# Cross attention with an expert feed-forward on one core: ScalarE issues the transfer of the maxima ahead of expert chunk 7, and two bf16 parts carry the negated maximum in place of three

## The chip, the core and the metric

One core of one Trainium2 chip runs the whole program. The metric is the device time of one execution in microseconds. The kernel before took 842.2 us (median of three runs, 841.02 to 843.84).

## What is computed

For each of 16 items of 256 tokens with 256 features:

```python
x = x + xattn(layernorm(x), ctx, masks)   # 16 query heads, 4 key/value heads, head width 16, rotary positions
x = x + ffn(layernorm(x))
# xattn: softmax(where(mask, q @ k.T / 4, min)) @ v, then @ w_out
# ffn: causal depthwise conv of 3 taps, pointwise pw, silu, residual -> x1
#      router logits -> top 2 of 8 experts -> their softmax rw
#      ye = silu(x1 @ expert_w + expert_b); moe = (sum_e rw_e * ye_e) @ out_w + out_b
#      h = rmsnorm(x1 + moe); h + gelu(h @ down) @ up
```

The softmax subtracts the row's maximum from every score before the exponential. A maximum that is off by a little changes the numerator and the denominator alike.

## The kernel before

Each engine has its own program, written out by hand, with a semaphore for each product. A function `pipeline` (L250) calls the engine's `body(b, p)` for b = -1 to 3, in a loop for b = 4 to 13, in pairs (waits in the loop compare with values in registers), and again written out for b = 14 to 18. A step b works on four items at once: the front (projection, rotation) of item b+1, attention of item b, residual and convolution of item b-1, experts and the end of item b-2. "Block 8" below is step b = 8.

*Scores twice.* Queries and keys are split into bf16 parts and stacked by transfers into q_stack and k_stack (96 rows of products and one mask row). `scores` (L996) computes the scores with queries on partitions, only for `maxima` on VectorE (L753). `scores_T` (L1015) computes them again with keys on partitions, from rows 0 to 99: the last three rows of q_stack hold the negated maximum in three bf16 parts, and those of k_stack hold ones, so the product arrives with the maximum already subtracted and ScalarE's `exp_chunk` (L532) can take the exponential from PSUM.

*The path of the maxima in step b*, in order:

1. VectorE: eight reductions (L753), then four small operations (L903, L904, L906, L907) that write the parts to mx_t, each waiting for the one ahead of it; the last raises m_ready.
2. TensorE: after expert chunk 7, two transposes of mx_t into g_bank[1] (L1177), mT_mm.
3. ScalarE: copy to mT (L632 through the helper at L540), mT_ready. On ScalarE this stands behind `ys_chunk(b, 7)` (L628), the Silu of expert chunk 7.
4. SyncE: the transfer of mT into three rows of q_stack (L364), m_rows_in. On SyncE it stands behind the transfers of the next item's first two terms (L348 to L358) and of xres (L361), and ahead of its third terms (L369, L374).
5. TensorE: `scores_T(b, p, 0)` waits for m_rows_in (L1022); then ScalarE's first exponential.

Meanwhile TensorE does the pointwise product pw (L1185) and the keys of item b+2 (L1073) behind the transposes. ScalarE, behind the copy, does two Silus on pw's result (L638), loads the table for Exp (L641) and waits for the scores. VectorE's combine pairs 2 and 3 (L769, eight operations behind the maxima) sum the experts' results; pair 3 needs chunks 6 and 7. TensorE transposes that sum (L986) between `scores_T` 0 and 1. ScalarE issues transfers itself in step -1 only (L591).

```python
                if M2:
                    ys_chunk(b, 7)
                if A:
                    wait(act, "mT_mm", b + 1)
                    wait(act, "m_rows_in", 16 * b)
                    copy(mT, g_bank[1].bitcast(BF16)[0:3 * NH, 0:T], "mT_ready")
```

Of the kernel before, what the change touches and what calls it, by code (L numbers as in the profile page):

```python
# [10 lines left out]
BF16 = mybir.dt.bfloat16  # L11
U32 = mybir.dt.uint32
U8 = mybir.dt.uint8
ALU = mybir.AluOpType
# [4 lines left out]
B, T, D = 16, 256, 256  # L19
NH, NG, DH = 16, 4, 16  # L20
R = NH // NG
P = 128
NT, NK = T // P, D // P
# [10 lines left out]
MASK_ROW = len(Q_TERMS) * DH  # L34
MAX_ROW = MASK_ROW + 1
S_ROWS = MASK_ROW + 1
ST_ROWS = MAX_ROW + 3
MASKED = -float(2.0 ** 100)

# [19 lines left out]
Q_DMAS, K_DMAS = 2 * len(Q_TERMS) + 1, len(K_TERMS) + 1  # L60
# [15 lines left out]
def build(nc, a, out):  # L76
    ctx = ExitStack()

    def sb(name, shape, dt=F32):
        return ctx.enter_context(nc.sbuf_tensor(name, shape, dt))[:]  # L80
# [7 lines left out]
    with ctx:  # L88
# [74 lines left out]
        v_aug = sb("v_aug", [P, 2, NT, NG, 32])  # L163

        mx = sb("mx", [P, NT, NH])
        mx_r = sb("mx_r", [P, NT, NH])
        mx_t = sb("mx_t", [P, NT, P], BF16)
        mT = sb("mT", [3 * NH, T], BF16)
        probs = carve(2, NG, 2 * T)
        o_sb = carve(2, 2 * T)  # L170
        rec = sb("rec", [P, NT, NH])
# [63 lines left out]
        def wait(eng, name, value):  # L235

            if isinstance(value, int) and value <= 0:
                return
            eng.wait_ge(S[name], value)
# [39 lines left out]
        def _(sp):  # L279
# [53 lines left out]
            def body(b, p):  # L333
                o = 1 - p
                if live(b + 2):
                    load(b + 2, p)
                if live(b - 3):
                    wait(sp, "y_ready", b - 2)
                    sp.dma_start(out[b - 3], y).then_inc(S["out_done"], 16)
                if live(b + 1):  # L340

                    n = b + 1
                    wait(sp, "st_mm", CHUNKS * b)
                    for term, ready in ((0, "t0_ready"), (1, "t1_ready")):
                        wait(sp, ready, n + 1)
                        for at, t in enumerate(K_TERMS):
                            if t == term:
                                sp.dma_start(k_stack[at * DH:(at + 1) * DH, o], qk_t[t][0:64, 2]).then_inc(S["k_stack_in"], 16)  # L348
                        for at, t in enumerate(Q_TERMS):
                            for half in range(2):  # L350
                                if t == term and not (isinstance(n, int) and n == 0 and term > 0):
                                    row = at * DH + half * HALF
                                    sp.dma_start(q_stack[row:row + HALF, o], qk_t[t][:, half]).then_inc(S["q_stack_in"], 16)
                        if term == 0:
                            mask_q = alive_dram[bass.ds(n, 1)].unsqueeze(1).to_broadcast([1, NH, T])
                            mask_k = key_dram[bass.ds(n, 1)].unsqueeze(1).to_broadcast([1, NG, T])
                            sp.dma_start(q_stack[MASK_ROW:MASK_ROW + 1, o], mask_q).then_inc(S["q_stack_in"], 16)
                            sp.dma_start(k_stack[MASK_ROW:MASK_ROW + 1, o], mask_k).then_inc(S["k_stack_in"], 16)  # L358
                if live(b):
                    wait(sp, "x1_ready", b)  # L360
                    sp.dma_start(xres, a["x_tok"][b]).then_inc(S["xres_in"], 16)  # L361

                    wait(sp, "mT_ready", b + 1)
                    sp.dma_start(q_stack[MAX_ROW:MAX_ROW + 3, p], mT).then_inc(S["m_rows_in"], 16)  # L364
                if live(b + 1):
                    wait(sp, "t2_ready", n + 1)
                    for at, t in enumerate(K_TERMS):
                        if t == 2:
                            sp.dma_start(k_stack[at * DH:(at + 1) * DH, o], qk_t[t][0:64, 2]).then_inc(S["k_stack_in"], 16)  # L369
                    for at, t in enumerate(Q_TERMS):  # L370
                        for half in range(2):
                            if t == 2 and not (isinstance(n, int) and n == 0):
                                row = at * DH + half * HALF
                                sp.dma_start(q_stack[row:row + HALF, o], qk_t[t][:, half]).then_inc(S["q_stack_in"], 16)  # L374
                if isinstance(b, int) and b == -1:
                    bias_stack()
# [139 lines left out]
        def _(act):  # L516
# [7 lines left out]
            def ys_chunk(b, e):  # L524
                m = b - 2
                wait(act, "ex_mm", CHUNKS * m + e + 1)

                wait(act, "comb_step", 16 * m + max(0, 4 * ((e - 4) // 2) + 4))
                s.activation(ys[:, e % 4].rearrange("p a d -> p (a d)"), e_bank[e % 2],  # L529
                             ACT.Silu).then_inc(S["ys_ready"], 1)  # L530
# [8 lines left out]
            def copy(dst, src, done):  # L539
                s.activation(dst, src, ACT.Copy).then_inc(S[done], 1)  # L540
# [10 lines left out]
            def body(b, p):  # L551
# [70 lines left out]
                if M1:  # L622
# [1 line left out]
                    wait(act, "pw_mm", m1)  # L624
                    wait(act, "cv_lo_ready", m1)
                    copy(flat(cv_hi), flat(cv), "cv_hi_ready")
                if M2:
                    ys_chunk(b, 7)  # L628
                if A:
                    wait(act, "mT_mm", b + 1)  # L630
                    wait(act, "m_rows_in", 16 * b)
                    copy(mT, g_bank[1].bitcast(BF16)[0:3 * NH, 0:T], "mT_ready")  # L632
                if M1:
                    if isinstance(b, int) and b == 1:
                        act.wait_ge(S["small_in"], 80)
# [65 lines left out]
        def _(dve):  # L701
# [7 lines left out]
            def link(ins, name, value):  # L709

                ins.then_inc(S[name], 1)
                dve.wait_ge(S[name], value)
# [34 lines left out]
            def maxima(b, c):  # L747
                q, g = c // NG, c % NG
                wait(dve, "s_mm", CHUNKS * b + c + 1)
                if c == 0:  # L750
                    wait(dve, "m_step", 3 * b)
                    wait(dve, "m_ready", b)
                v.tensor_reduce(mx[:, q, R * g:R * g + R], sc[(c + 1) % 2].rearrange("p (r n) -> p r n", r=R),  # L753
                                axis=AX.X, op=ALU.max).then_inc(S["max_ready"], 1)
# [60 lines left out]
            def body(b, p):  # L815
# [80 lines left out]
                if A:  # L896
                    maxima(b, 5)
                    maxima(b, 6)
                    maxima(b, 7)

                    wait(dve, "max_ready", CHUNKS * (b + 1))
                    wait(dve, "mT_mm", b)
                    link(v.tensor_scalar(mx_t[:, :, 0:NH], mx, -1.0, None, ALU.mult), "m_step", 3 * b + 1)  # L903
                    link(v.scalar_tensor_tensor(mx_r, mx, -1.0, mx_t[:, :, 0:NH], ALU.mult, ALU.subtract),  # L904
                         "m_step", 3 * b + 2)
                    link(v.tensor_copy(mx_t[:, :, NH:2 * NH], mx_r), "m_step", 3 * b + 3)  # L906
                    v.tensor_tensor(mx_t[:, :, 2 * NH:3 * NH], mx_r, mx_t[:, :, NH:2 * NH],  # L907
                                    ALU.subtract).then_inc(S["m_ready"], 1)
                if M2:
                    combine(b, p, 2)  # L910
                    combine(b, p, 3)
# [395 lines left out]
```

## Time and profile before

| | |
|---|---|
| median of the runs | 842.2 us (841.02 to 843.84) |
| profiled execution | 836.9 us, span 835.1 us |
| TensorE matmuls busy | 687.9 us, 82% of the span |
| VectorE, ScalarE, GpSimd busy | 506.6, 456.2, 258.8 us |
| mean granted TensorE clock | 0.932 of full speed |
| one step in the middle | some 45.6 us |

The busy shares are averages over the whole span; no engine is busy all the time, and the steps are long chains across engines. The chain view follows the end of the program back from wait to wait. A wait for several semaphores is put down to the one that came last. The time of a transfer in the chain is from its issue to its landing.

### The profile page before, as it was taken

To read this page: it belongs to the slowest core of one execution; us is meant where nothing else is said; L and a number is where in the kernel's file an instruction comes from. 1 tells how busy PE (TensorE), PEld (TensorE's weight loads), DVE (VectorE), ACT (ScalarE), POOL (GpSimd) and SP (SyncE) were. 2 spreads that over 40 slices of the span, in tenths; PEclk is the share of its full clock that TensorE was granted. 3 is DMA by queue.
4 is the path that set the end of the run, shared out by engine and by line. 5 is a ranking of instruction groups with operands and counts; after the bars stand their busy time and mean duration, and the time that the engine had idled before them with its cause. 6 is when DMAs were issued, how large, how long until landed. Compare 5 with 4: busy or idle time off the path is not lost.

```text
span 835.1 us, 13839 instructions
## 1 busy us (share of the span) xinstructions
PE 687.9 (82%) x4226; PEld 476.2 (57%) x4226; DVE 506.6 (61%) x1092; ACT 456.2 (55%) x727; POOL 258.8 (31%) x435
## 2 busy tenths in 40 slices
PE   3447589998979898999889798979889997978684
PEld 2312446574756575666657575656656574655553
DVE  5354738476767758574757576675847475653431
ACT  1314264756566565657565665656574656565432
POOL 4220232423325142414243241424152423212211
PEclk9558589999999999999999999999999999999886
DMA  6540313131221213131312212131313031000000
GB/s 180 122 95 18 53 35 53 35 56 45 39 63 31 43 42 52 33 65 34 63 36 44 55 32 49 36 48 46 53 33 65 9 54 22 27 2 13 0 13 13
DMA packets 49074, 37.76 MB, mean 45 GB/s; under 512 B 7856, under 2 KB 40016, under 8 KB 48912
## 3 DMA queue, kind: packets, MB, share of 16 engines
q1 hardware_dynamic: 48224, 36.95, 20.6%
q10 hardware_dynamic: 816, 0.39, 0.4%
q8 instruction: 17, 0.28, 0.1%
q14 instruction: 17, 0.14, 0.1%
HBM read 16.98 MB, written 4.21 MB: 25 GB/s over the span
## 4 chain that ended last, share of the span: by engine, by line
PE 45%; issue 15%; DVE 12%; POOL 11%; ACT 8%; DMA 5%; SPq 2%; ACTq 1%; POOLq 1%; DVEq 0%
PE e L975 8%; PE e L977 7%; PE e L976 7%; DVE mx L753 5%; DMA q_stack<-mT 4%; PE sc L1010 4%; PE e L980 4%; PE sc L1027 3%; PE g L1042 3%; DVE work L894 2%; ACT work L536 2%; POOL work L507 2%; POOL hot L498 2%; PE g L986 2%; PE e L1210 2%
## 5 line engine op out<-in xcount | busy, mean ns | idle before, releaser
L753 DVE TENSOR_REDUCE mx<-sc 128x4 f32<-128x1024 f32 x128 | 152.9, 1218 | 20.1 <-PE sc L1010 19.8
L529 ACT ACTIVATE work<-e 128x512 f32<-128x512 f32 x128 | 74.5, 594 | 109.5 <-PE e L980 109.5
L536 ACT ACTIVATE work<-sc 128x1024 f32<-128x1024 f32 x128 | 124.2, 1027 | 16.1 <-PE sc L1027 15.8
L975 PE MATMUL e<-w_hi,u_hi 128*128 128x512 f32 x256 | 113.2, 442 | 0.0
L1010 PE MATMUL sc<-k_stack,q_stack 97*128 97x256 bf16 x512 | 79.3, 285 | 35.8 <-DVE mx L753 35.7
L977 PE MATMUL e<-w_hi,u_lo 128*128 128x512 f32 x256 | 103.6, 405 | 0.0
L976 PE MATMUL e<-w_lo,u_hi 128*128 128x512 f32 x256 | 102.9, 402 | 0.0
L769 DVE SCALAR_TENSOR_TENSOR work<-work,rw 128x256 f32<-128x256 f32 x224 | 93.8, 482 | 12.1 <-ACT work L529 6.9
L1027 PE MATMUL sc<-q_stack,k_stack 100*128 100x512 bf16 x256 | 72.1, 396 | 31.9 <-DMA q_stack<-mT 20.8
L1010 PEld LDWEIGHTS sc<-k_stack,q_stack 97*128 97x128 bf16 x512 | 49.9, 102 | 56.9 <-DVE mx L753 43.2
L1042 PE MATMUL g<-work,v_aug 128*32 128x512 f32 x512 | 69.9, 618 | 2.9 <-ACT work L536 2.8
L745 DVE TENSOR_TENSOR hT_lo<-e,hT_hi 128x512 fp32r<-128x512 f32 x32 | 22.1, 692 | 81.8 <-ACT hT_hi L540 81.8
L980 PE MATMUL e<-bias_rows,ones_b 128*128 128x512 bf16 (+1 forms) x192 | 70.2, 365 | 0.0
L1027 PEld LDWEIGHTS sc<-q_stack,k_stack 100*128 100x128 bf16 x256 | 20.0, 99 | 80.1 <-ACT work L536 41.2
L459 POOL TENSOR_TENSOR cv_lo<-work,cv_hi 128x512 fp32r<-128x512 f32 x16 | 20.7, 1295 | 131.5 <-ACT cv_hi L540 131.5
L977 PEld LDWEIGHTS e<-w_hi,u_lo 128*128 128x128 f32 x256 | 49.3, 193 | 11.3
L976 PEld LDWEIGHTS e<-w_lo,u_hi 128*128 128x128 f32 x256 | 49.7, 194 | 6.3
L975 PEld LDWEIGHTS e<-w_hi,u_hi 128*128 128x128 f32 x256 | 49.3, 192 | 6.8
L925 DVE SCALAR_TENSOR_TENSOR work<-e,rstd,norm_w 128x256 f32<-128x256 f32 x32 | 14.0, 480 | 60.2 <-POOL rstd L477 60.2
L464 POOL TENSOR_TENSOR work<-z,work 128x512 f32<-128x512 f32 x16 | 21.7, 1355 | 84.7 <-ACT work L638 84.7
L540 ACT ACTIVATE onT_hi<-g 128x512 fp32r<-128x512 f32 x16 | 9.6, 598 | 59.2 <-PE g L986 59.2
L980 PEld LDWEIGHTS e<-bias_rows,ones_b 128*128 128x128 bf16 x192 | 19.0, 99 | 38.2 <-issue 36.6
(180 smaller groups left out, 1590.3 us busy)
## 6 DMA issues: line engine op xcount, KB each, us to landing
q_stack<-qk_t SPq DMA_DIRECT2D x186, 64.0 KB
xin<-in_x_tok SPq DMA_DIRECT2D x16, 256.0 KB, 3.0
ctxin<-in_ctx_T SPq DMA_DIRECT2D x16, 256.0 KB, 3.0
xres<-in_x_tok SPq DMA_DIRECT2D x16, 256.0 KB, 3.9
out_y<-work SPq DMA_DIRECT2D x16, 256.0 KB, 2.0
k_stack<-qk_t SPq DMA_DIRECT2D x96, 32.0 KB
work<-in_w_experts SPq DMA_DIRECT2D x1, 2048.0 KB, 9.5
rope_q<-in_rope_q SPq DMA_DIRECT2D x1, 512.0 KB, 4.5
```

Of the source, the lines that this page charges most:

```text
L529: s.activation(ys[:, e % 4].rearrange("p a d -> p (a d)"), e_bank[e % 2], ACT.Silu).then_inc(S["ys_ready"], 1)
L536: s.activation(probs[:, r % 2, 2 * (c % 2):2 * (c % 2) + 2].rearrange("p g n -> p (g n)"), sc[c % 2], ACT.Exp).then_inc(S["exp_ready"], 1)
L745: v.tensor_tensor(flat(dst), src, flat(hi).bitcast(F32), ALU.subtract).then_inc(S[done], 1)
L753: v.tensor_reduce(mx[:, q, R * g:R * g + R], sc[(c + 1) % 2].rearrange("p (r n) -> p r n", r=R), axis=AX.X, op=ALU.max).then_inc(S["max_re ...
L769: v.scalar_tensor_tensor(acc[:, q], src, weight, acc[:, q], ALU.mult, ALU.add).then_inc(S["comb_step"], 1)
L975: t.matmul(dst, l_hi, r_hi, start=start, stop=False)
L976: t.matmul(dst, l_hi, r_lo, start=False, stop=False)
L977: return t.matmul(dst, l_lo, r_hi, start=False, stop=stop)
L980: return t.matmul(dst, ones_b, bias_rows[:, at:at + n], start=False, stop=stop)
L1010: last = t.matmul(sc[(c + 1) % 2][:, r * T:(r + 1) * T], q_stack[0:S_ROWS, p, R * g + r, q * P:(q + 1) * P], k_stack[0:S_ROWS, p, g], star ...
L1027: last = t.matmul(sc[c % 2][:, i * 512:(i + 1) * 512], k_stack[0:ST_ROWS, p, g, kt * P:(kt + 1) * P], q_stack[0:ST_ROWS, p, R * g + 2 * ha ...
L1042: last = t.matmul(g_bank[half][32 * g:32 * g + 32], v_aug[:, p, kt, g], probs[:, r % 2, g], start=(kt == 0), stop=(kt == NT - 1))
```

## The change

Three edits. `MAX_TERMS = 2`: the stack has two rows for the maximum, mT has 32 rows of 256 elements and not 48, and VectorE writes the second part straight into mx_t; the third part and the tile mx_r go. The transfer of mT goes from SyncE to ScalarE, right behind the copy. Copy and transfer stand ahead of `ys_chunk(b, 7)`. The issue on ScalarE also waits for q_stack_in of this item and for the copy's own semaphore.

```diff
--- before.py
+++ after.py
@@ -34,7 +34,8 @@
 MASK_ROW = len(Q_TERMS) * DH
 MAX_ROW = MASK_ROW + 1
 S_ROWS = MASK_ROW + 1
-ST_ROWS = MAX_ROW + 3
+MAX_TERMS = 2
+ST_ROWS = MAX_ROW + MAX_TERMS
 MASKED = -float(2.0 ** 100)
 
 
@@ -163,9 +164,8 @@
         v_aug = sb("v_aug", [P, 2, NT, NG, 32])
 
         mx = sb("mx", [P, NT, NH])
-        mx_r = sb("mx_r", [P, NT, NH])
         mx_t = sb("mx_t", [P, NT, P], BF16)
-        mT = sb("mT", [3 * NH, T], BF16)
+        mT = sb("mT", [MAX_TERMS * NH, T], BF16)
         probs = carve(2, NG, 2 * T)
         o_sb = carve(2, 2 * T)
         rec = sb("rec", [P, NT, NH])
@@ -359,9 +359,6 @@
                 if live(b):
                     wait(sp, "x1_ready", b)
                     sp.dma_start(xres, a["x_tok"][b]).then_inc(S["xres_in"], 16)
-
-                    wait(sp, "mT_ready", b + 1)
-                    sp.dma_start(q_stack[MAX_ROW:MAX_ROW + 3, p], mT).then_inc(S["m_rows_in"], 16)
                 if live(b + 1):
                     wait(sp, "t2_ready", n + 1)
                     for at, t in enumerate(K_TERMS):
@@ -624,12 +621,15 @@
                     wait(act, "pw_mm", m1)
                     wait(act, "cv_lo_ready", m1)
                     copy(flat(cv_hi), flat(cv), "cv_hi_ready")
-                if M2:
-                    ys_chunk(b, 7)
                 if A:
                     wait(act, "mT_mm", b + 1)
                     wait(act, "m_rows_in", 16 * b)
-                    copy(mT, g_bank[1].bitcast(BF16)[0:3 * NH, 0:T], "mT_ready")
+                    copy(mT, g_bank[1].bitcast(BF16)[0:MAX_TERMS * NH, 0:T], "mT_ready")
+                    wait(act, "q_stack_in", 16 * Q_DMAS * (b + 1))
+                    wait(act, "mT_ready", b + 1)
+                    s.dma_start(q_stack[MAX_ROW:MAX_ROW + MAX_TERMS, p], mT).then_inc(S["m_rows_in"], 16)
+                if M2:
+                    ys_chunk(b, 7)
                 if M1:
                     if isinstance(b, int) and b == 1:
                         act.wait_ge(S["small_in"], 80)
@@ -748,7 +748,7 @@
                 q, g = c // NG, c % NG
                 wait(dve, "s_mm", CHUNKS * b + c + 1)
                 if c == 0:
-                    wait(dve, "m_step", 3 * b)
+                    wait(dve, "m_step", b)
                     wait(dve, "m_ready", b)
                 v.tensor_reduce(mx[:, q, R * g:R * g + R], sc[(c + 1) % 2].rearrange("p (r n) -> p r n", r=R),
                                 axis=AX.X, op=ALU.max).then_inc(S["max_ready"], 1)
@@ -900,12 +900,9 @@
 
                     wait(dve, "max_ready", CHUNKS * (b + 1))
                     wait(dve, "mT_mm", b)
-                    link(v.tensor_scalar(mx_t[:, :, 0:NH], mx, -1.0, None, ALU.mult), "m_step", 3 * b + 1)
-                    link(v.scalar_tensor_tensor(mx_r, mx, -1.0, mx_t[:, :, 0:NH], ALU.mult, ALU.subtract),
-                         "m_step", 3 * b + 2)
-                    link(v.tensor_copy(mx_t[:, :, NH:2 * NH], mx_r), "m_step", 3 * b + 3)
-                    v.tensor_tensor(mx_t[:, :, 2 * NH:3 * NH], mx_r, mx_t[:, :, NH:2 * NH],
-                                    ALU.subtract).then_inc(S["m_ready"], 1)
+                    link(v.tensor_scalar(mx_t[:, :, 0:NH], mx, -1.0, None, ALU.mult), "m_step", b + 1)
+                    v.scalar_tensor_tensor(mx_t[:, :, NH:2 * NH], mx, -1.0, mx_t[:, :, 0:NH], ALU.mult,
+                                           ALU.subtract).then_inc(S["m_ready"], 1)
                 if M2:
                     combine(b, p, 2)
                     combine(b, p, 3)
```

Places where the order moves. ScalarE in the loop, from the high part of cv to the Exp table. The names: work<-e is expert chunk 7 (L529, after the change L526), work<-g,pw_b the Silus on pw. Before:

```order
L540 ACTIVATE cv_hi<-work 128x512 [waits cv_lo_ready,pw_mm,conv_step]
L239 REGISTER_ALU
L529 ACTIVATE work<-e 128x512 [waits comb_step,ex_mm]
L239 REGISTER_ALU [waits mT_mm]
L540 ACTIVATE mT<-g 48x256 [waits m_rows_in]
L638 ACTIVATE work<-g,pw_b 128x256 [waits pw_mm]
L638 ACTIVATE work<-g,pw_b 128x256
L641 ACT_TABLE_LOAD
```

and now:

```order
L537 ACTIVATE cv_hi<-work 128x512 [waits cv_lo_ready,pw_mm,conv_step]
L239 REGISTER_ALU [waits mT_mm]
L537 ACTIVATE mT<-g 32x256 [waits m_rows_in]
L630 DMA q_stack<-mT 2x16x256 [waits mT_ready,q_stack_in]
L239 REGISTER_ALU
L526 ACTIVATE work<-e 128x512 [waits comb_step,ex_mm]
L638 ACTIVATE work<-g,pw_b 128x256 [waits pw_mm]
L638 ACTIVATE work<-g,pw_b 128x256
L641 ACT_TABLE_LOAD
```

Chunk 7 has come to stand behind the copy and an issue, with the register instruction for its wait between.

VectorE in the loop, from the last maximum's parts to the first combine (work<-work,rw). Before:

```order
L903 TENSOR_SCALAR mx_t<-mx 128x2x16 [waits mT_mm,max_ready]
L904 SCALAR_TENSOR_TENSOR mx_r<-mx,mx_t 128x32 [waits m_step]
L906 CAST mx_t<-mx_r 128x2x16 [waits m_step]
L907 TENSOR_TENSOR mx_t<-mx_r,mx_t 128x2x16 [waits m_step]
L769 SCALAR_TENSOR_TENSOR work<-work,rw 128x256 [waits comb_step,ys_ready]
```

and now:

```order
L903 TENSOR_SCALAR mx_t<-mx 128x2x16 [waits mT_mm,max_ready]
L904 SCALAR_TENSOR_TENSOR mx_t<-mx,mx_t 128x2x16 [waits m_step]
L769 SCALAR_TENSOR_TENSOR work<-work,rw 128x256 [waits comb_step,ys_ready]
```

Two operations, each with a wait for the one ahead, are gone.

SyncE in the loop, from the second terms of the next item's stacks. Before:

```order
L348 DMA k_stack<-qk_t 16x4x256
L353 DMA q_stack<-qk_t 8x16x256 x4
L361 DMA xres<-in_x_tok 128x512 [waits x1_ready]
L364 DMA q_stack<-mT 3x16x256 [waits mT_ready]
L369 DMA k_stack<-qk_t 16x4x256 [waits t2_ready]
L374 DMA q_stack<-qk_t 8x16x256 x2
```

and now:

```order
L348 DMA k_stack<-qk_t 16x4x256
L353 DMA q_stack<-qk_t 8x16x256 x4
L361 DMA xres<-in_x_tok 128x512 [waits x1_ready]
L366 DMA k_stack<-qk_t 16x4x256 [waits t2_ready]
L371 DMA q_stack<-qk_t 8x16x256 x2
```

The issue between xres and the third terms has left SyncE.

## Rows read from the trace of the kernel before

**Rows 1.** The page, part 4: the chain's shares by line.

```profile
PE e L975 8%; PE e L977 7%; PE e L976 7%; DVE mx L753 5%; DMA q_stack<-mT 4%; PE sc L1010 4%; PE e L980 4%; PE sc L1027 3%; PE g L1042 3%; DVE work L894 2%; ACT work L536 2%; POOL work L507 2%; POOL hot L498 2%; PE g L986 2%; PE e L1210 2%
```

**Rows 2.** List of waits: engine, line, waited for; us in total, times, longest us.

```profile
PE sc L1027 <- DMA q_stack<-mT: 20.8, 15, 6.6
...
ACT mT L540 <- PE g L1177: 15.8, 11, 5.8
```

**Rows 3.** Timeline, block 8, VectorE: start us, us, instruction, idle before.

```profile
420.13 0.19 DVE L904 SCALAR_TENSOR_TENSOR mx_r<-mx,mx_t 128x32 f32<-128x32 f32 x1
...
420.76 3.25 DVE L769 SCALAR_TENSOR_TENSOR work<-work,rw 128x256 f32<-128x256 f32 x8
```

**Rows 4.** Timeline, block 8, TensorE.

```profile
420.81 0.28 PE L1177 MATMUL g<-ident_b,mx_t 128*128 128x128 bf16 x2 [0.91 <-DVE mx_t L907]
...
425.28 0.60 PE L986 MATMUL e<-ident,work 128*128 128x128 f32 x4
```

**Rows 5.** Timeline, block 8, ScalarE.

```profile
419.94 0.60 ACT L529 ACTIVATE work<-e 128x512 f32<-128x512 f32 x1 [2.80 <-PE e L980]
421.22 0.38 ACT L540 ACTIVATE mT<-g 48x256 bf16<-48x256 bf16 x1 [0.68 <-PE g L1177]
422.62 0.84 ACT L638 ACTIVATE work<-g,pw_b 128x256 f32<-128x256 f32 x2 [1.02 <-PE g L977]
423.48 1.28 ACT L641 ACT_TABLE_LOAD   x1
```

**Rows 6.** Chain of waits in block 8, in order of time: start us, us, what.

```profile
421.14 0.04 ACTq L239
...
421.62 2.74 DMA q_stack<-mT
...
424.41 0.62 PE sc L1027 x2
...
425.13 0.06 ACT work L536
```

**Rows 7.** Single lines: DMA issues; duration ns min/median/max, first and last start us.

```profile
L591 ACTq DMA_DIRECT2D q_stack<-qk_t x6: 624/691/1543, 25.9 to 30.3; - x6
...
L353 SPq DMA_DIRECT2D q_stack<-qk_t x156: 608/609/1085, 25.3 to 686.8; - x156
...
L364 SPq DMA_DIRECT2D q_stack<-mT x16: 764/778/802, 57.8 to 739.2; - x16
```

**Rows 8.** Timeline, block 0, SyncE's issues.

```profile
53.70 3.53 SPq L353 DMA_DIRECT2D q_stack<-qk_t  x4
57.27 0.45 SPq L361 DMA_DIRECT2D xres<-in_x_tok  x1
```

**Rows 9.** Chain of waits in block 0.

```profile
57.77 3.97 DMA q_stack<-mT
```

**Rows 10.** DMA view, 421.0 to 424.6 us: packets of one transfer of the maxima.

```profile
DMA packets 51, 0.02 MB, mean 7 GB/s; under 512 B 3, under 2 KB 51, under 8 KB 51
```

**Rows 11.** Timeline, block 7, ScalarE, where TensorE was slowed.

```profile
375.14 0.60 ACT L529 ACTIVATE work<-e 128x512 f32<-128x512 f32 x1 [3.71 <-PE e L980]
375.64 0.36 ACT L540 ACTIVATE mT<-g 48x256 bf16<-48x256 bf16 x1
377.48 0.84 ACT L638 ACTIVATE work<-g,pw_b 128x256 f32<-128x256 f32 x2 [1.48 <-PE g L977]
378.34 1.28 ACT L641 ACT_TABLE_LOAD   x1
379.63 1.94 ACT L536 ACTIVATE work<-sc 128x1024 f32<-128x1024 f32 x2
```

**Rows 12.** Chain of waits in block 7: the transposes.

```profile
375.11 0.40 PE g L1177 x2
```

**Rows 13.** Timeline, block 1, ScalarE.

```profile
105.53 1.28 ACT L638 ACT_TABLE_LOAD   x1 [2.33 <-PE g L977]
```

**Rows 14.** Timeline, block 0, ScalarE.

```profile
53.46 0.38 ACT L540 ACTIVATE mT<-g 48x256 bf16<-48x256 bf16 x1 [5.79 <-PE g L1177]
```

## Prediction, made before the change was run

> **What bounds the kernel.** I read the page's chain first. TensorE's matmuls carry it, with one transfer beside them: the move of the negated maxima into q_stack is 4% of the chain [rows 1]. The list of waits then says where: TensorE stood idle 20.8 us in 15 waits for that transfer, and ScalarE waited for the transposes of L1177 in only 11 of the 16 steps [rows 2]; in the other five its own work stood in front. All of this lies at one place of each step, between the last maximum and the first exponential, so I read block 8 there on four engines.
>
> Block 8 (it stands for nine alike: 3, 4, 6, 8, 9, 11, 12, 14, 15): four small VectorE operations follow the last maximum [rows 3], then the transposes, 420.81 to 421.09, for which TensorE had stood idle 0.91 us [rows 4], the copy mT, 421.22 to 421.60 [rows 5], then a transfer that takes 2.79 us from SyncE's issue at 421.62 to the scores at 424.41, and the first exponential at 425.13 [rows 6]. Beside this chain ScalarE has its own: Silu of expert chunk 7 at 419.94, the two Silus on pw from 422.62, the table load from 423.48 to 424.76 [rows 5]. So the exponential waited for the transfer, yet ScalarE was only 0.37 us from being the bound itself. That 0.37 us is the most that a faster transfer alone could give here.
>
> **The change, part by part.**
>
> *Two VectorE operations fewer.* The step from the second operation to the combine behind the fourth is 420.13 to 420.76; with the pair L906 and L907 gone, the maxima are ready at 420.32 in place of 420.75: 0.43 us earlier [rows 3]. TensorE waited for just that [rows 4], so the transposes, the pw matmuls behind them and both Silus on pw may start 0.43 us earlier too. This moves ScalarE's chain as well as the transfer.
>
> *The copy and the transfer ahead of chunk 7, on ScalarE.* SyncE issued within 0.02 us of the copy's end, so a change of queue alone gives nothing in a steady step. What it costs: an engine is held while it issues. ScalarE's six transfers at the start held it 624, 691 (median) and up to 1543 ns each, where SyncE took 609 for the like [rows 7]; SyncE's own 16 issues of mT took 764 to 802 ns, median 778 [rows 7]. I take 0.78 us. Queued behind it are chunk 7's Silu (0.60 us) and all that follows it on ScalarE.
>
> Block 8 written out anew: copy 420.79 to 421.17; issue 421.19 to 421.97; chunk 7 from about 422.10 to 422.70. (In the loop, ScalarE's register instructions ahead of a wait show as 0.04 us with gaps around them, some 0.1 us together, as at 421.14 [rows 6]; after an issue nothing hides them.) The Silus on pw could start at 422.19 but start at 422.70, end at 423.56, and the table load ends at 424.85. The transfer lands at 421.19 + 2.79 = 423.98, which allows an exponential at 424.70. ScalarE is later: 424.85 against 425.13, a gain of 0.28 us; without register gaps it is 0.38, and three of the nine lie outside the loop. I take 0.3 us times nine = **2.7 us**. The bounds: 0.43 us if ScalarE isn't held, nothing if its hold is 0.3 us longer than I take.
>
> *Fewer rows.* A third of the 24 KB goes. One such transfer is 51 packets, three of them under 512 B [rows 10], so 48 rows and three small writes. I cost this at nothing: in the nine steps ScalarE, not the transfer, is last after the change, so only block 0 could win by a shorter landing, at most a third of the 2.0 us between the end of an issue and its landing [rows 6, 7], 0.7 us. The Trainium skill, "DMA: Bandwidth & Descriptors", section "Why a DMA increments its semaphore by 16 and not by 1", says that such a transfer uses as many engines as divide the slowest dimension of both sides: 3 for 3 and 48, then 2 for 2 and 32, so 16 rows on each engine both times. The three small writes agree with it. By that rule block 0 wins nothing by the fewer rows either, and the sum stands; going by bytes it would be up to 0.7 us more.
>
> *The five other steps* (2, 5, 7, 10, 13). TensorE was slowed there and chunk 7 ran later. In block 7 the transposes ended at 375.51 [rows 12], the copy waited behind chunk 7 until 375.64, and the exponential at 379.63 followed straight on ScalarE's table load, not on the transfer; the Silus on pw started at 377.48, when pw was done [rows 11]. Anew: copy 375.56 to 375.92, issue to 376.72, chunk 7 to about 377.4, Silus at 377.48 as before: no gain. The other four gain between nothing and 0.27 us by the same working. Five times 0.1 = **0.5 us**.
>
> *Block 1.* No chunk 7; the Silu table load at 105.53 waits for pw [rows 13], which comes 0.43 us earlier: **0.4 us**.
>
> *Block 0.* Here the queue matters. The copy was done at 53.84 [rows 14], but SyncE still had four transfers of the next item's queries from 53.70 to 57.23 and xres at 57.27 [rows 8]; it issued the maxima at 57.77 and they landed 3.97 us later, at 61.74 [rows 9]. On ScalarE the copy ends at 53.41, the issue starts at 53.43. Landing: 2.79 us as in a steady step, 56.22, or 3.97 us as here plus a hold of 1543 in place of 780 ns, 58.16. I take 57.0, between them, as SyncE's transfers occupy the same engines but the 256 KB of xres no longer stand ahead: 61.74 - 57.0 = **4.7 us**; bounds 3.6 and 5.5. Nothing else of the step is late: ScalarE has only a table load before its exponential.
>
> *Moved waits.* SyncE no longer waits for mT before the third terms of the next item, but those wait for GpSimd's subtraction, which comes later than mT, so in steady steps nothing moves. ScalarE's wait for q_stack_in has long been met, as the scores needed the same rows. Chunk 7 now ends at 422.70 in place of 420.54, and VectorE's last four combines need it: the first four run 420.32 to 421.95, the last four 422.70 to 424.33, and TensorE took the sum at 425.28 before, some 424.8 then [rows 3, 4]. That cover is 0.5 us; the exponentials between cover more before the next operation on ScalarE would be late.
>
> The sum: 4.7 + 0.4 + 2.7 + 0.5 = **8.3 us**. The profiled execution took 836.9 us (span 835.1), which is 5.3 under the median; I expect it at 828.6, and the median at 842.2 - 8.3 = **833.9 us**.
>
> **Rivals.**
> - *The hold eats the steady gain.* If ScalarE's issue takes 0.3 us more than I take, the nine give nothing, as would the five; block 0 and 1 are left, less a little: 4.8 us, 837.4. For: the 691 ns median is 82 over SyncE's 609, on which 0.78 may grow. Against: 0.78 already includes what this shape costs over those.
> - *Held long in every step: slower.* The place is ScalarE between copy and chunk 7, in 14 steps. At 1543 ns block 8's exponential comes at 425.6 (0.5 later), block 7's at 380.4 (0.7 later): +4.5 + 3.7, less 3.9 for block 0 and 0.4 for block 1: 3.9 slower, 846.1. It turns from gain to loss at about 1.28 us per issue. Against: nobody else issues at that time in a steady step, and the median of the six was 691 ns [rows 7].
>
> **How the numbers follow.** My forecast (gains of 6.5 to 11) 0.7; the eaten steady gain 0.15; hidden 0.1; long holds 0.05. A measurement of this kernel tells about 0.3% (2.5 us) from no change. Faster 0.85, same 0.1, slower 0.05. Range: the bounds of block 0 (3.6 to 5.5) with 0 to 5.4 for the rest (0.43 times nine, four times 0.27, 0.4) gives 831.3 to 838.6; a landing shorter by up to 0.7 us in block 0 takes the low end to 830.6. The other cases lie inside, or beyond the high end with some 0.15 of the chance.
>
> **What would show it.** In the profile after: ScalarE's issue near 0.78 us; in block 8's like the exponential directly behind the table load, with no wait for the scores, and chunk 7 directly behind the issue; 34 packets per transfer; in block 0 an issue some 4 us sooner after the last maximum. TensorE's 20.8 us of waiting for the transfer should fall by some 5 us, mostly from block 0. It is wrong if the issue is above 1.1 us, if the exponential still waits for the transfer, or if block 0's landing takes over 4.5 us.

## The result: slower by 2.5%

The changed kernel takes 860.9 us (859.34 to 865.38, four runs) against 841.6 us (836.46 to 843.84) of the kernel before: a ratio of 1.0247, 95% interval 1.0186 to 1.0308. The forecast was 833.9 us, with a range up to 838.6. The profiled execution took 859.3 us; span against span the two differ by 22.4 us, 857.5 to 835.1.

The page after (parts 1, 4 and 5; the last number of a group is the idle time of the engine ahead of it):

```profile
span 857.5 us, 13783 instructions
...
PE 704.9 (82%) x4226; PEld 478.9 (56%) x4226; DVE 531.6 (62%) x1060; ACT 456.8 (53%) x727; POOL 259.3 (30%) x435
...
PE 46%; DVE 18%; issue 15%; POOL 10%; ACT 7%; SPq 1%; ACTq 1%; DMA 1%; POOLq 1%; DVEq 0%
PE e L972 8%; PE e L974 7%; PE e L973 7%; DVE work L769 6%; DVE mx L753 5%; PE sc L1007 4%; PE e L977 4%; PE g L1039 4%; PE sc L1024 3%; DVE work L894 2%; POOL work L504 2%; POOL hot L495 2%; PE g L983 2%; PE e L1207 2%; PE g L972 1%
...
L769 DVE SCALAR_TENSOR_TENSOR work<-work,rw 128x256 f32<-128x256 f32 x224 | 124.6, 615 | 25.0 <-ACT work L526 19.7
...
L983 PE MATMUL e<-ident,work 128*128 128x128 f32 x128 | 23.4, 311 | 35.6 <-DVE work L769 30.9
```

and the same group of combines on the page before:

```profile
L769 DVE SCALAR_TENSOR_TENSOR work<-work,rw 128x256 f32<-128x256 f32 x224 | 93.8, 482 | 12.1 <-ACT work L529 6.9
```

VectorE has a larger share of the chain (18%, and 12% before), and it isn't the maxima: the combines (L769), as many as before, are busy 124.6 us and not 93.8, 615 ns on average and not 482. TensorE stands idle 30.9 us for them before the transposes of the experts' sum (L983). That is a wait that [rows 4] did not have at 425.28. The list of waits after says the same, and that ScalarE now waits for the transposes of the maxima in all 16 steps, not in 11 [rows 2]:

```profile
ACT mT L537 <- PE g L1174: 62.6, 16, 5.5
...
PE e L983 <- DVE work L769: 30.9, 15, 2.4
...
DVE work L769 <- ACT work L526: 19.7, 18, 2.6
...
PE sc L1024 <- DMA q_stack<-mT: 9.5, 14, 1.8
```

The last line is the wait that the change was meant for. It fell from 20.8 us [rows 2] to 9.5.

The place is the one that the prediction worked out, so block 8 again, first VectorE and GpSimd (timelines: start us, us, instruction, idle before):

```profile
425.66 0.19 DVE L904 SCALAR_TENSOR_TENSOR mx_t<-mx,mx_t 128x32 bf16<-128x32 f32 x1
425.86 1.67 DVE L769 SCALAR_TENSOR_TENSOR work<-work,rw 128x256 f32<-128x256 f32 x4
428.29 3.98 DVE L769 SCALAR_TENSOR_TENSOR work<-work,rw 128x256 f32<-128x256 f32 x4 [0.75 <-ACT work L526]
```

```profile
428.97 1.23 POOL L461 TENSOR_TENSOR work<-z,work 128x512 f32<-128x512 f32 x1 [4.95 <-ACT work L638]
430.17 1.82 POOL L467 TENSOR_TENSOR qk_t<-qk_r,qk_t 128x768 bf16<-128x768 f32 x1
```

The two operations fewer do what they should: 425.66 to 425.86, where [rows 3] had 420.13 to 420.76. The first four combines take 1.67 us. The last four start at 428.29, when chunk 7 is there, and take 3.98 us. Inside that stretch lie GpSimd's addition for u (428.97 to 430.20) and its subtraction for the third terms (430.17 to 431.99). The last two of them as one line of the trace (duration ns min/median/max, first and last start us):

```profile
L769 DVE SCALAR_TENSOR_TENSOR work<-work,rw x2: 1403/1629/1855, 429.1 to 430.4; 128x256 f32<-128x256 f32 x2
```

An operation that takes 479 ns elsewhere took 1403 and 1855 ns here, each behind one of GpSimd's. In the kernel before, GpSimd's addition came at 423.53, when VectorE had 0.48 us left to do (it was done at 424.01 [rows 3]). There the addition was the second to come, and the one that was held a little: 1.52 us, where it takes 1.18 with VectorE idle (pool_after_sum below).

```profile
423.53 1.52 POOL L464 TENSOR_TENSOR work<-z,work 128x512 f32<-128x512 f32 x1 [5.05 <-ACT work L638]
425.02 1.64 POOL L470 TENSOR_TENSOR qk_t<-qk_r,qk_t 128x768 bf16<-128x768 f32 x1
```

Now ScalarE and TensorE in block 8 of the change:

```profile
426.31 0.37 ACT L537 ACTIVATE mT<-g 32x256 bf16<-32x256 bf16 x1 [3.64 <-PE g L1174]
426.77 0.62 ACTq L630 DMA_DIRECT2D q_stack<-mT  x1
427.57 0.60 ACT L526 ACTIVATE work<-e 128x512 f32<-128x512 f32 x1 [0.88 <-DVE work L769]
428.06 0.83 ACT L638 ACTIVATE work<-g,pw_b 128x256 f32<-128x256 f32 x2
428.91 1.28 ACT L641 ACT_TABLE_LOAD   x1
430.20 1.94 ACT L533 ACTIVATE work<-sc 128x1024 f32<-128x1024 f32 x2
```

```profile
429.01 1.04 PE L1024 MATMUL sc<-q_stack,k_stack 99*128 99x512 bf16 x4 [0.48 <-DMA q_stack<-mT]
432.40 0.65 PE L983 MATMUL e<-ident,work 128*128 128x128 f32 x4 [2.35 <-DVE work L769]
...
434.46 1.93 PE L1039 MATMUL g<-work,v_aug 128*32 128x512 f32 x8
```

ScalarE did as forecast or better [rows 5]: the issue took 0.62 us, chunk 7 came 0.18 us behind it, the table load follows the Silus and the exponential follows the table load at 430.20. That is 4.54 us behind L904, where it had been 5.00 [rows 3, 6]. But TensorE stands from 430.05 to 432.40 for the sum, and the second scores and the values stand behind it. They are also slow: eight L1039 matmuls take 1.93 us. The windows view gives the clock that was granted to TensorE, as a share of full speed (columns: busy us and instructions of each engine, PEclk, DMA share, GB/s):

```profile
core 0: us, PE busy (x) PEld busy (x) DVE busy (x) ACT busy (x) POOL busy (x), PEclk, DMA share, GB/s
429.00:432.40 3.40, 1.04 (x4) 0.32 (x5) 3.27 (x3) 3.13 (x3) 2.98 (x2) 1.00 0.00 0
432.40:436.40 4.00, 4.00 (x17) 1.11 (x17) 2.20 (x6) 2.94 (x4) 0.00 (x0) 0.60 0.47 95
```

Behind the idle 2.35 us TensorE's clock is at its lower level, 1.2 GHz, for much of the next stretch (0.60 of full speed over 4.0 us). From block 3 on this is in every step, 6 to 10 us behind the copy. The kernel before has such a piece in four of these steps only, and at another place, at the end of the step. From the copy of block 3 to that of block 15 TensorE was at its lower level for some 50 us in the change and 14 us in the kernel before (worked out from the granted clock in windows of 1 us). The steps, from the copy in one block to that in the next, grow from 45.6 to 47.7 us (medians of the nine from block 4 to 13).

Block 0 did as forecast. Issue and landing on ScalarE's queue, from the chain of waits, against [rows 9]:

```profile
53.07 3.10 DMA q_stack<-mT
```

It landed at 56.17 in place of 61.74, or 3.56 us behind the copy's start (52.61) in place of 8.28. The distance from the copy in block 0 to that in block 1 fell from 49.36 us [rows 14] to 44.58: 4.8 us.

### The profile page after: what moved, and what is told of

It is laid out like the page before. It is cut to its first block, busy times and chain, and to the rows that moved or that the text cites. A ratio compares the mean times of both kernels' runs of the same rounds, so it can differ in the third digit from the quotient of the medians.

```text
span 857.5 us, 13783 instructions
## 1 busy us (share of the span) xinstructions
PE 704.9 (82%) x4226; PEld 478.9 (56%) x4226; DVE 531.6 (62%) x1060; ACT 456.8 (53%) x727; POOL 259.3 (30%) x435
## 4 chain that ended last, share of the span: by engine, by line
PE 46%; DVE 18%; issue 15%; POOL 10%; ACT 7%; SPq 1%; ACTq 1%; DMA 1%; POOLq 1%; DVEq 0%
PE e L972 8%; PE e L974 7%; PE e L973 7%; DVE work L769 6%; DVE mx L753 5%; PE sc L1007 4%; PE e L977 4%; PE g L1039 4%; PE sc L1024 3%; DVE work L894 2%; POOL work L504 2%; POOL hot L495 2%; PE g L983 2%; PE e L1207 2%; PE g L972 1%
## 5 line engine op out<-in xcount | busy, mean ns | idle before, releaser
L769 DVE SCALAR_TENSOR_TENSOR work<-work,rw 128x256 f32<-128x256 f32 x224 | 124.6, 615 | 25.0 <-ACT work L526 19.7
L526 ACT ACTIVATE work<-e 128x512 f32<-128x512 f32 x128 | 74.4, 594 | 76.4 <-PE e L977 64.1
L1024 PE MATMUL sc<-q_stack,k_stack 99*128 99x512 bf16 x256 | 79.0, 436 | 13.0 <-DMA q_stack<-mT 9.5
L1039 PE MATMUL g<-work,v_aug 128*32 128x512 f32 x512 | 79.0, 694 | 2.8 <-ACT work L533 2.7
L1024 PEld LDWEIGHTS sc<-q_stack,k_stack 99*128 99x128 bf16 x256 | 23.6, 105 | 58.8 <-ACT work L533 24.4
L983 PE MATMUL e<-ident,work 128*128 128x128 f32 x128 | 23.4, 311 | 35.6 <-DVE work L769 30.9
L471 POOL TENSOR_SCALAR ms<-ssum 128x2 f32<-128x2 f32 x16 | 3.1, 191 | 143.2 <-ACT work L667 143.2
L983 PEld LDWEIGHTS e<-ident,work 128*128 128x128 f32 x128 | 14.7, 150 | 55.1 <-issue 25.9
```

The lines of the kernel that those rows point to most:

```text
L769: v.scalar_tensor_tensor(acc[:, q], src, weight, acc[:, q], ALU.mult, ALU.add).then_inc(S["comb_step"], 1)
L983: last = t.transpose(dst[:, k * T + q * P:k * T + (q + 1) * P], src[:, q, k * P:(k + 1) * P], ident)
L1024: last = t.matmul(sc[c % 2][:, i * 512:(i + 1) * 512], k_stack[0:ST_ROWS, p, g, kt * P:(kt + 1) * P], q_stack[0:ST_ROWS, p, R * g + 2 * ha ...
L1039: last = t.matmul(g_bank[half][32 * g:32 * g + 32], v_aug[:, p, kt, g], probs[:, r % 2, g], start=(kt == 0), stop=(kt == NT - 1))
```

## The experiments

Steps are medians of the nine from block 4 to 13. Each ratio is against the kernel before, run again beside the kernel of that line; its median there was between 840.4 and 842.8 us.

| kernel | chunk 7 | issuer | parts | other | median us | ratio, 95% interval | step us |
|---|---|---|---|---|---|---|---|
| before | first | SyncE | 3 | | 841.6 | 1 | 45.6 |
| the change | last | ScalarE | 2 | | 860.9 | 1.0247 (1.0186 to 1.0308) | 47.7 |
| chunk7_first | first | ScalarE | 2 | | 824.6 | 0.980 (0.973 to 0.987) | 44.7 |
| sync_issues | last | SyncE | 2 | | 830.6 | 0.987 (0.979 to 0.994) | 44.6 |
| two_parts | first | SyncE | 2 | | 830.8 | 0.988 (0.980 to 0.995) | 44.6 |
| issue_only | first | ScalarE | 3 | | 838.5 | 0.997 (0.994 to 0.999) | 45.6 |
| three_parts | last | ScalarE | 3 | | 874.5 | 1.039 (1.030 to 1.047) | 48.3 |
| pool_after_sum | last | ScalarE | 2 | both GpSimd operations wait for the sum | 831.3 | 0.987 (0.980 to 0.994) | 45.1 |
| hold_t2 | last | ScalarE | 2 | the subtraction waits | 830.7 | 0.986 (0.982 to 0.991) | 45.1 |
| filler | last | ScalarE | 2 | TensorE busy in the wait | 842.1 | 1.002 (0.999 to 1.005) | 46.1 |
| late_transposes | first | ScalarE | 2 | transposes held | 853.2 | 1.012 (1.004 to 1.021) | 47.2 |
| fill_landing | first | ScalarE | 2 | two matmuls in the landing | 826.0 | 0.980 (0.972 to 0.988) | 44.7 |

**chunk7_first: the order undone.** The change, with chunk 7's Silu ahead of the copy again (the middle is left out at the three dots):

```diff
+                if M2:
+                    ys_chunk(b, 7)
                 if A:
                     wait(act, "mT_mm", b + 1)
...
                     s.dma_start(q_stack[MAX_ROW:MAX_ROW + MAX_TERMS, p], mT).then_inc(S["m_rows_in"], 16)
-                if M2:
-                    ys_chunk(b, 7)
```

> The change with one part undone: the Silu of expert chunk 7 stands again ahead of the copy; ScalarE still issues the transfer, two parts. Theory C (the late chunk 7 pushes VectorE's last four combines into GpSimd's addition for u and its subtraction, the two block each other, and the sum of the experts comes 2 us late): the combines run without a stop behind the maxima and end before the addition, as before; the two parts then give 0.43 us a step, the transfer lands some 2.3 us behind an issue of 0.62 us, the first exponential comes 0.5 to 0.8 us sooner than before in a step, block 0 keeps its 4.8 us: 825 to 832 us. Theory L (chunk 7 being late is enough, no collision needed): the same here. Theory R (the issue on ScalarE or its queue is what costs): stays at 850 us or more.

824.6 us, at the low end of what was expected: 4% under the change, 2% under the kernel before, and the fastest version of all (6.2 us under two_parts, of which block 0 explains 4.8). The first exponential comes 3.54 us behind the copy's start in most steps, where the change has 3.9. ScalarE's issue as such costs nothing; theory R falls. Theories C and L both stand.

**pool_after_sum: chunk 7 late, no collision.** The change, with GpSimd's addition for u (and so the subtraction behind it) held until all 16 combines of the step are done:

```diff
+                if M2:
+                    wait(pool, "comb_step", 16 * m2 + 16)
                 if M1:
                     wait(pool, "sp_ready", 2 * m1 + 2)
```

> The change as it is, with one wait added: GpSimd starts its addition for u only when VectorE has done all 16 combines of the step. Chunk 7 is as late as in the change. Theory C: the last four combines take 1.65 us again, not 3.98, TensorE transposes the sum right behind the first scores, the steps fall to some 45.1 us, 829 to 835 us in all. Theory L: the sum is late by the chunk alone, the wait only delays GpSimd too: 860 us or more. Theory R: 860 us.

831.3 us. Chunk 7 is as late as in the change, but the last four combines take 1.68 us, GpSimd follows, and TensorE takes the sum right behind the first scores. VectorE, GpSimd and TensorE in block 8 (timelines; lines have moved by two):

```profile
413.52 1.67 DVE L771 SCALAR_TENSOR_TENSOR work<-work,rw 128x256 f32<-128x256 f32 x4
416.05 1.68 DVE L771 SCALAR_TENSOR_TENSOR work<-work,rw 128x256 f32<-128x256 f32 x4 [0.86 <-ACT work L528]
```

```profile
417.81 1.18 POOL L463 TENSOR_TENSOR work<-z,work 128x512 f32<-128x512 f32 x1 [6.12 <-DVE work L771]
418.94 1.64 POOL L469 TENSOR_TENSOR qk_t<-qk_r,qk_t 128x768 bf16<-128x768 f32 x1
```

```profile
417.86 0.65 PE L985 MATMUL e<-ident,work 128*128 128x128 f32 x4
```

That the late chunk is enough (L) falls; the two engines' operations in the same stretch are what it takes. And the gain, 9 us against the 840.4 us of the kernel before beside it, is close to the forecast: this kernel is what the prediction had worked out for the change. The late chunk isn't free all the same. This kernel is 6.7 us slower than chunk7_first: its first exponential stands behind ScalarE's issue and chunk 7, some 3.9 us behind the copy, and its steps are 45.1 us and not 44.7.

**hold_t2: half of the collision.** The same wait, but ahead of the subtraction for the third terms only:

> The change with half of the collision taken away: GpSimd's subtraction for the third terms (the 1.8 us operation) waits for VectorE's 16 combines, its addition for u (1.2 us) doesn't. Theory C, with each operation blocking VectorE for about its own length: one combine is still caught behind the addition, none behind the subtraction, the last four take some 2.8 us (1.67 without, 3.98 with both), the steps lie between those of the change (47.7 us) and of the kernel where both wait (45.1): 46.0 to 47.0, 840 to 852 us in all. If only one of the two operations mattered it would be 831 (the subtraction) or 860 us (the addition).

The durations came as expected, the time did not. The last four combines take 2.60 us, between 1.67 and 3.98, and TensorE stands 0.96 us for them:

```profile
416.81 2.60 DVE L771 SCALAR_TENSOR_TENSOR work<-work,rw 128x256 f32<-128x256 f32 x4 [0.76 <-ACT work L528]
```

```profile
419.54 0.65 PE L985 MATMUL e<-ident,work 128*128 128x128 f32 x4 [0.96 <-DVE work L771]
```

The edit of this kernel against the change:

```diff
                 if Fr:
 
+                    if M2:
+                        wait(pool, "comb_step", 16 * m2 + 16)
                     wait(pool, "t1_ready", n + 1)
```

Yet the steps are 45.1 us and the run takes 830.7, as if there were no collision: the case that the expectation gave as "only the subtraction matters". So a sum that is 0.9 us later than in pool_after_sum costs nothing; that cover is there. What costs 30 us is the rest: the step from 0.96 us of idle time to 2.35.

**filler: the clock by itself.** The change, with matmuls whose results nobody uses in TensorE's wait (they are work added, and the transposes overwrite their bank):

```diff
                 if M2:
+                    wait(pe, "ys_ready", CHUNKS * m2 + 8)
+                    for _ in range(8):
+                        t.matmul(e_bank[1], u_hi[:, p, 0, 0:P], w_k(w_hi, "experts")[:, 0, 0:512], start=True, stop=True)
                     wait(pe, "comb_step", 16 * m2 + 16)
-                    wait(pe, "ys_ready", CHUNKS * m2 + 8)
```

> The change with eight matmuls added (512 columns each, into a bank that the transposes overwrite, results unused) where TensorE waits 2.4 us for the sum of the experts. The collision stays as it is, and the sum comes as late as before. Theory K (part of the 2.2 us per step is the clock, which falls to 1.2 GHz for a piece of each step behind that idle time): the granted clock stays at its higher level there, the matmuls behind the wait run at full speed, the steps get 0.6 to 1.2 us shorter, 845 to 853 us. If the clock has no part, 859 to 865 us.

842.1 us, 18.8 us less than the change, for useless work, and steps 1.6 us shorter. That is more than the 0.6 to 1.2 us (845 to 853 us) that were expected of the clock. The sum comes as late as before (6.04 us behind the copy, 6.09 in the change); what differs is what comes behind it. TensorE and the windows view, to be held against those of the change (eight L1039 matmuls in 1.07 us and not 1.93; granted clock 1.00 and not 0.60):

```profile
420.57 2.19 PE L1194 MATMUL e<-w_hi,u_hi 128*128 128x512 f32 x8
423.22 0.66 PE L983 MATMUL e<-ident,work 128*128 128x128 f32 x4 [0.46 <-DVE work L769]
...
424.67 1.07 PE L1039 MATMUL g<-work,v_aug 128*32 128x512 f32 x8
```

```profile
420.00:423.30 3.30, 2.84 (x13) 1.78 (x12) 3.17 (x3) 3.00 (x3) 2.88 (x2) 1.00 0.00 0
423.30:427.00 3.70, 3.70 (x28) 2.19 (x28) 2.20 (x6) 2.94 (x4) 0.00 (x0) 1.00 0.41 76
```

**late_transposes: idle time without a collision.** chunk7_first, with one more wait of TensorE ahead of the transposes:

```diff
                     wait(pe, "ys_ready", CHUNKS * m2 + 8)
+                    if Fr:
+                        wait(pe, "t2_ready", n + 1)
```

> chunk7_first (no collision, steps of 44.6 us) with TensorE's transposes of the experts' sum held until GpSimd's subtraction for the third terms is done, some 1.5 us behind the sum. No operation of VectorE is slowed. Theory K (idle time of TensorE at this place brings a piece of each step at 1.2 GHz): the pieces at the lower level come once in each step as in the change, and the steps grow to 46.5 to 47.5 us, 850 to 862 us in all, though hold_t2 showed that transposes 0.9 us late cost nothing. If the clock needs the collision, or a longer wait: steps of 44.8 to 45.5, 828 to 836 us.

853.2 us, as expected of theory K and 28.6 over chunk7_first, with VectorE undisturbed (eight combines in 3.26 us in block 9). Here is block 9, TensorE's transposes and the windows ahead of and behind them:

```profile
477.87 0.63 PE L983 MATMUL e<-ident,work 128*128 128x128 f32 x4 [1.81 <-POOL qk_t L467]
```

```profile
474.50:477.80 3.30, 1.06 (x5) 0.31 (x4) 0.59 (x2) 3.25 (x4) 3.12 (x2) 1.00 0.00 0
477.90:481.90 4.00, 4.00 (x16) 1.03 (x16) 2.20 (x6) 2.94 (x4) 0.00 (x0) 0.57 0.30 70
```

The same picture as in the change, 1.81 us of idle time and then 0.57 of full speed, with nothing wrong on VectorE. Not each step has it (steps of 44.9 to 49.4 us). The piece at the lower level is there in the seven of the blocks 4 to 13 in which TensorE stood idle 1.70 to 1.83 us ahead of these transposes, and missing in the three (6, 8 and 11) in which it stood 1.20 to 1.60 us. In the change each of the blocks 3 to 13 has it, with 2.04 to 2.35 us.

**two_parts, issue_only, sync_issues, three_parts: the three edits apart.**

two_parts, the kernel before with the two parts alone:

> The kernel before with two parts of the maximum and not three, nothing else: SyncE issues, chunk 7 ahead of the copy. All theories: the maxima are ready 0.43 us sooner, copy and transfer too; the exponential comes 0.3 to 0.4 us sooner in some 13 steps, block 0 gains at most 0.4: 835 to 839 us. If the two parts themselves cost something (nothing here says so) it is 842 or more.

issue_only, the kernel before with the issue on ScalarE alone:

> The kernel before with the transfer issued by ScalarE behind its copy and nothing else: three parts, chunk 7 ahead of the copy. The new queue should matter in block 0 alone, 4.8 us sooner; in the steady steps the issue comes some 0.06 us later behind the copy than SyncE's, and the landing takes the 2.8 us of before: steps of 45.5 to 45.6 us, 834 to 838 us. If the shorter landing in the runs with two parts (2.3 us in place of 2.8) were the queue's and not the rows', it would be here too, and the steps would fall below 45.3.

sync_issues, the change with the issue back on SyncE:

> The change with SyncE as the issuer again: copy ahead of chunk 7, two parts, no hold on ScalarE. Chunk 7 then starts right behind the copy, 0.8 us sooner than in the change. Theory C: VectorE's last four combines start without a stop and end about when GpSimd's addition starts, so at most one of them is caught: 834 to 842 us, without block 0's gain. Theory L: chunk 7 is in time, the same. Theory R (ScalarE's issue costs): the same, so this run says with chunk7_first whether order or issuer alone is harmless: both harmless means it takes the two together.

three_parts, the change with three parts again:

> The change with three parts of the maximum again, the rest as changed (ScalarE issues ahead of chunk 7). The collision hangs on chunk 7's place behind the issue and not on the parts: the last four combines take some 4 us, steps of 47.7 to 48.6 us, 860 to 872 us. If the two parts had a share in the loss, it would fall to 850 or less.

two_parts came out better than expected, 830.8 us and not 835 to 839, by steps of 44.6. Beside the 0.43 us of VectorE the landing is shorter: SyncE's issue at 414.97 and the scores at 417.34 are 2.37 us apart in block 8, where [rows 6] has 2.79.

```profile
414.97 0.68 SPq L364 DMA_DIRECT2D q_stack<-mT  x1
```

```profile
417.34 1.04 PE L1024 MATMUL sc<-q_stack,k_stack 99*128 99x512 bf16 x4 [0.56 <-DMA q_stack<-mT]
```

It isn't the queue: issue_only moves three rows from ScalarE and needs 2.77 us (block 9):

```profile
464.03 0.72 ACTq L632 DMA_DIRECT2D q_stack<-mT  x1
```

```profile
466.80 1.04 PE L1027 MATMUL sc<-q_stack,k_stack 100*128 100x512 bf16 x4 [1.02 <-DMA q_stack<-mT]
```

issue_only gained 0.35% (838.5 us; 834 to 838 expected), all of it in block 0, with steps as before.

sync_issues (830.6 us; 834 to 842 expected, so no combine was caught at all) has chunk 7 behind the copy but without the issue between: chunk 7 starts 0.28 us behind the copy's start, and the last four combines follow the first four without a pause. They end 0.5 us behind the start of the addition, as in the kernel before, and again it is the addition that is held (some 1.53 us). So order alone is harmless and the issuer alone is harmless; the two together push chunk 7 to 1.26 us behind the copy's start.

three_parts (874.5 us, steps of 48.3) was expected at 860 to 872; the collision is the same (3.98 us), and the two parts are no part of the loss but a relief, 13.6 us by the medians and some 12 by the ratios. Part of that is the clock again: from block 3 to 15 TensorE was at its lower level some 65 us here and 50 in the change.

**fill_landing: a better version?** chunk7_first, with two such matmuls where TensorE waits for the landing.

> chunk7_first with two matmuls added (unused results) where TensorE waits some 0.5 us for the landing of the maxima. If that wait has a part in the lower pieces that are left there (9 behind block 3), there are fewer, 819 to 823 us; if not, the same within 0.3%, 823 to 827 us. The loss mechanism of the change has no part in this run; it looks for a better version.

826.0 us, no different, as the second case of the expectation has it. chunk7_first stays the best.

## Why the prediction was wrong

Its direction was wrong, and one step carries that.

- *Moved waits, the cover of chunk 7.* This is the step that failed. It saw that the last four combines would start only at 422.70 and gave them 1.63 us as before, to end at 424.33 with 0.5 us to spare. It left out who else works there: the rows of GpSimd in block 8 before, 423.53 to 426.66 (above), were not read. In the change the combines took 3.98 us. With GpSimd out of the way (pool_after_sum) they took 1.68 us behind a chunk just as late, and the kernel took 831.3 us and not 860.9. The Trainium skill has the rule in "SBUF — State Buffer", section "Who interferes with whom": a VectorE instruction with two inputs in SBUF contends with a GpSimd instruction that reads SBUF, and issue order decides which of the two blocks the other. The durations of 1403 and 1855 ns, each behind an operation of GpSimd, agree, and so does GpSimd's 1.52 us in the kernel before, where it was the second. This was the rule against the change to weigh.
- *The size of a late sum.* Even with the delay known, a sum of terms would have missed most of it. pool_after_sum's steps are 45.1 us, the filler's 46.1, the change's 47.7. So the late sum itself costs 1.0 us a step, and the clock that falls behind it 1.6. In whole runs: 831.3, 842.1 and 860.9 us, 10.8 for the delay and 18.8 for the clock. The second figure has a check: between the blocks 3 and 15 the change is at the lower level for some 50 us and the filler for 14, and half of the difference, as an estimate of what the lower level costs, is 18. The first is less clean, as pool_after_sum is at the lower level for 26 us there, more than the filler, so the delay alone costs somewhat more than 10.8. The prediction had no term for the clock: it read five steps in which TensorE was slowed, and took their number and place as given. The Trainium skill, "TensorE: Matmul & The Clock Gate", "What's actually happening", says that the array's clock is low unless activity releases it; the stretch ahead of the fall (1.04 us busy of 3.40) and the one in the filler (2.84 of 3.30, no fall) agree.
- *Two operations fewer, 0.43 us.* Right: in block 8 the copy starts 0.65 us behind L904, where it was 1.09 us.
- *Fewer rows, nothing.* Wrong in its size. Two rows' transfer lands 0.4 to 0.5 us sooner than three rows' (2.24 us in the change, 2.77 in issue_only, both from ScalarE). The packets are as in the section of the Trainium skill that the prediction cites ("DMA: Bandwidth & Descriptors"), two small writes where there were three:

```profile
DMA packets 34, 0.02 MB, mean 5 GB/s; under 512 B 2, under 2 KB 34, under 8 KB 34
```

  So by that section two engines with 16 rows each are at work in place of three, yet the landing didn't stay. Some 0.1 us is the issue (0.62 against 0.72 us). The rest isn't explained. It mattered beyond block 0 where chunk 7 stands first: there the exponential comes 3.54 us behind the copy with two rows (chunk7_first) and some 3.95 with three (issue_only). In the change itself it stands behind ScalarE's own work either way.
- *The hold on ScalarE, 0.78 us.* Its 16 issues as one line of the trace:

```profile
L630 ACTq DMA_DIRECT2D q_stack<-mT x16: 621/627/682, 53.1 to 760.3; - x16
```

- *Block 0, 4.7 us.* About right. From the copy's start to the landing it is 3.56 us and was 8.28, 4.7 us less; the prediction has 3.97 and so 4.3 less, beside 0.43 for the earlier copy. The landing itself took 3.10 us where it assumed 3.57.
- *The slower rival.* It had the right place (ScalarE between copy and chunk 7) and the wrong mechanism: it wanted a hold above 1.28 us. Half of that was enough, as the work that it delayed was needed by VectorE.
- *What would show it wrong.* None of the three signs appeared: the issue was short, the exponential followed the table load, block 0 landed in time. TensorE's wait for the transfer even fell by 11 us and not by 5. All these looked at the chain that the change was meant for, and the loss was beside it.

## What to carry to other kernels

When an operation moves later, follow its result to the next engine and ask what else runs in the stretch where that engine will now work, not only whether it is still in time; a pair of engines that block each other turns a delay of 0.75 us into 3. A wait on TensorE has two prices, its length and the clock behind it: here 0.96 us cost nothing and 2.35 us cost 2.6 us a step, of which the clock was the larger part. And of three edits in one change, two were worth 2% and the third, harmless while SyncE issued, cost 4% beside them: undo them one at a time before judging the whole.

## What was not expected of the hardware

- Eight matmuls of 512 columns with unused results made the changed kernel 18.8 us faster, by keeping the granted clock at 2.4 GHz over a wait (1.00 against 0.60 in the stretch behind).
- A transfer of 32 rows of 512 B landed some 0.5 us sooner than one of 48 rows (2.24 and 2.77 us from issue to scores).
- The costs are not in proportion: with transposes 0.9 us late (hold_t2) the step is that of no delay (45.1 us); 1.4 us more makes 47.7.
